# Softmax column sums folded from 128 to 64 partitions before the matmul that adds them up

## The chip, the cores and the metric

The kernel runs on one core of a Trainium2 chip. The metric is the time of one launch on the device in microseconds (us). Before the change it is 2754.04 us, the median of three runs (2751.36 to 2754.76).

## The reference

The reference is one transformer layer over x of shape (4, 1024, 512): attention with 16 heads of 128, in which each softmax is summed over its queries and then multiplied by V, a layer norm, a mixture of 32 experts beside a shared one, and a second layer norm. The part that the change touches is this:

```python
scores = jnp.einsum('bhqd,bhkd->bhqk', q, k) / jnp.sqrt(jnp.float32(D_HEAD))
probs = jax.nn.softmax(scores, axis=-1)
values = jnp.einsum('bhqk,bhkd->bhkd', probs, v)   # the sum over q of probs[q, k], times v[k]
values = values.transpose(0, 2, 1, 3).reshape(b, s, N_HEADS * D_HEAD)
out = jnp.einsum('bsf,fh->bsh', values, w_o)
```

## The kernel before

The attention goes through 64 heads (4 batches of 16), in pairs; a head has eight turns (t = 0 to 7), one for each 128 queries. In a turn TensorE computes 128 x 1024 scores (`scores`, 6 matmuls of 512 columns), VectorE their maximum, ScalarE the exponentials, and VectorE adds these, divided by their row sums, into `colsum` (128 x 1024). The matmuls take float32r operands, and each number goes in as a rounded high part and the low part that the rounding left; so the turns also carry the projections of the next head (12 matmuls in each of six turns), the output projection of the pair before (24 matmuls in each of the two others), and the splitting of weights and activations by ScalarE (high parts) and VectorE or GpSimd (low parts). The sum of `colsum` over its 128 partitions, spread to all partitions, is a matmul against a matrix of ones (`spread`); it comes in turn 2 of the next head, and in turn 3 VectorE multiplies V by it (`times_v`). Each engine works through its instructions in the order in which they stand, and the functions named `pair` give that order.

Of the kernel before, what the change touches and what calls it, by code (L numbers as in the profile page):

```python
# [6 lines left out]
F32R = mybir.dt.float32r  # L7
# [4 lines left out]
AX_X = mybir.AxisListType.X  # L12

P = 128
NB = 512
HI, LO = 0, 1

# [85 lines left out]
def layer(nc, ctx, calls, acc, out):  # L103
# [11 lines left out]
    M = B * H  # L115
# [80 lines left out]
    val = by_two(rows_b[:])  # L196
    with ExitStack() as own_ctx:
        colsum = sb("colsum", [P, S], of=own_ctx)
        cs = sb("cs", [P, 2, S], F32R, of=own_ctx)
        w_sb = sb("w_sb", [P, 2, 3, C, DH], F32R, of=own_ctx)  # L200
        wo_raw = sb("wo_raw", [P, 2, D], of=own_ctx)
        wo_sb = sb("wo_sb", [P, 2, 2, D], F32R, of=own_ctx)
        v_sb = sb("v_sb", [P, 2, S], of=own_ctx)
        val2 = sb("val2", [P, 2, 2, S], F32R, of=own_ctx)
        ones = sb("ones", [P, P], F32R, of=own_ctx)
        neg_max = sb("neg_max", [P, 2, 1], of=own_ctx)
        rowsum = sb("rowsum", [P, 2, 1], of=own_ctx)
        inv = sb("inv", [P, 2, 1], of=own_ctx)
    ones_f = rows_c[:, 0, 0:P]
    first_x = [x_raw.rearrange("p c t -> p (c t)")]  # L210
    for buf in (ex, val):
# [96 lines left out]
    in_y = [sem(f"in_y{j}") for j in range(T)]  # L308
    out_y = [sem(f"out_y{j}") for j in range(T)]
    pe_s, pe_g, pe_cs, pe_o = sem("pe_s"), sem("pe_g"), sem("pe_cs"), sem("pe_o")  # L310
    act_e, act_g, act_cs, act_val = sem("act_e"), sem("act_g"), sem("act_cs"), sem("act_val")
    act_w, act_wo, act_x = sem("act_w"), sem("act_wo"), sem("act_x")
    dve_m, dve_r, dve_p, dve_g = sem("dve_m"), sem("dve_r"), sem("dve_p"), sem("dve_g")
# [7 lines left out]
    out_a = {q: sem(f"out_a{q}") for q in (1, 2, 6, 7)}  # L321
    pool_k, pe_k, dve_k, act_wt = sem("pool_k"), sem("pe_k"), sem("dve_k"), sem("act_wt")
    act_s, dve_s, pool_s = sem("act_s"), sem("dve_s"), sem("pool_s")
    pool_i, pool_c = sem("pool_i"), sem("pool_c")
    ro_c, ln_c = sem("ro_c"), sem("ln_c")
    act_q, scaled, act_ln, po_c = sem("act_q"), sem("scaled"), sem("act_ln"), sem("po_c")
    pe_t, act_t, dve_t = sem("pe_t"), sem("act_t"), sem("dve_t")
# [305 lines left out]
    def _(pool):  # L633
# [9 lines left out]
        def lo_wo(m, r):  # L643
            on_pool.wait_ge(act_wo, m + 1)
            pool.tensor_tensor(wo_sb[:, r, LO], wo_raw[:, r], rounded(wo_sb[:, r, HI]), ALU.subtract)\  # L645
                .then_inc(pool_wo, 1)

        def lo_x(k):
            on_pool.wait_ge(act_x, k + 1)
            par, at = x_piece(k)  # L650
            for c in range(C):
                ins = pool.tensor_tensor(xt_part(par, LO, c, at, P), x_raw[:, c],  # L652
                                         rounded(xt_part(par, HI, c, at, P)), ALU.subtract)
            ins.then_inc(pool_x, 1)
# [18 lines left out]
        def pair(i):  # L673
            for s in range(2):
                n = 2 * i + s
                if s == 0 and not is_first(i):
                    lo_wo(n - 2, 0)
                if not is_last(i):
                    lo_w(n + 2, Q)
                if s == 0 and not is_first(i):  # L680
                    lo_wo(n - 1, 1)
                if not is_last(i):
                    lo_w(n + 2, K)
                if s == 0:
                    lo_x(T + i)
                if finished(i, s) is not None:
                    scale_x(finished(i, s))
                if not is_last(i):
                    lo_w(n + 2, V)
# [24 lines left out]
            link.step(pool.tensor_tensor(a, o_mv[:, i, at, 0], g, ALU.mult))  # L714
            pool.tensor_scalar(o_shift[:, i, at], a, -1.0, None, ALU.mult).then_inc(pool_o, 1)

        pool.memset(ident[:], 0.0).then_inc(pool_i, 1)
        pool.memset(every[:], 1.0).then_inc(pool_i, 1)
        pool.memset(rows_a_own[:, TT * D:], 0.0).then_inc(pool_c, 1)
        pool.memset(taken[:], 0.0).then_inc(pool_c, 1)  # L720
        pool.wait_ge(pool_i, 2)
        pool.affine_select(out=ident[:], in_=ident[:], compare_op=ALU.not_equal, fill=1.0, base=0,
                           pattern=[[-1, P]], channel_multiplier=1).then_inc(pool_c, 1)
        pool.affine_select(out=before[:], in_=every[:], compare_op=ALU.is_gt, fill=0.0, base=0,
# [55 lines left out]
    def _(act):  # L780
# [143 lines left out]
        def hi_g(m, par, g):  # L924
# [8 lines left out]
            else:  # L933
                if g == 0:
                    on_act.wait_ge(pe_s, T * (m - 1))
                act.activation(qk[:, par, r, HI, at], p_g[:, g % 2], ACT.Copy,  # L936
                               scale=SCALE if r == Q else 1.0).then_inc(act_g, 1)

        def hi_cs(m):
            on_act.wait_ge(dve_p, T * (m + 1))  # L940
            on_act.wait_ge(pe_cs, 2 * m)
            act.copy(cs[:, HI], colsum[:]).then_inc(act_cs, 1)

        def hi_val(m, r, i):
            on_act.wait_ge(dve_v, 2 * (m + 1))
# [10 lines left out]
        def pair(i):  # L956
            for s in range(2):
                n = 2 * i + s
                project = not (is_last(i) and s == 1)
                for t in range(T):  # L960
                    if t >= 1 and project and group_at(i, t - 1) is not None:
                        hi_g(n + 1, 1 - s, group_at(i, t - 1))
                    if t == 1 and not (is_first(i) and s == 0):
                        hi_cs(n - 1)
                    if s == 0 and not is_first(i):
                        if t == 1:
                            hi_wo(n - 2, 0, i)
                        if t == 2:
                            hi_val(n - 2, 0, i)
                        if t == 4:  # L970
                            hi_wo(n - 1, 1, i)
                        if t == 5:
                            hi_val(n - 1, 1, i)
                    if t in (3, 5, 7) and not is_last(i):
                        hi_w(n + 2, (t - 3) // 2)
                    if t == 6 and s == 0:
                        hi_x(T + i, H * (i >> 3) + 1)
                    if is_last(i) and s == 1 and t in LAST_HEAD_ROWS:
                        hi_t(0, LAST_HEAD_ROWS[t])
                        hi_t(0, LAST_HEAD_ROWS[t] + 1)  # L980
                    exp_tile(n, t)
                    if 1 <= t <= TT and finished(i, s) is not None:
                        read_x(finished(i, s), [t - 1])
                    if t == 7 and finished(i, s) is not None:
                        write_x(finished(i, s), range(2))
                    if t == 0 and written(i, s) is not None:
                        write_x(written(i, s), range(2, TT))
# [17 lines left out]
        hi_w(1, V)  # L1005
        pairs(act, pair)

        hi_cs(M - 1)
        sigmoid(0, 0)
        hi_wo(M - 2, 0, PAIRS)  # L1010
        hi_wo(M - 1, 1, PAIRS)
# [122 lines left out]
    def _(dve):  # L1134
# [193 lines left out]
        def add_tile(n, t):  # L1328

            tau = n * T + t  # L1330
            on_dve.wait_ge(act_e, tau + 1)
            dve.reciprocal(inv[:, t % 2], rowsum[:, t % 2]).then_inc(dve_r, 1)  # L1332
            on_dve.wait_ge(dve_r, tau + 1)
            if t == 0:
                on_dve.wait_ge(act_cs, n)
                on_dve.wait_ge(dve_cs, n)
                dve.tensor_scalar(colsum[:], ex[:, 0], inv[:, 0], None, ALU.mult).then_inc(dve_p, 1)
            else:
                on_dve.wait_ge(dve_p, tau)
                dve.scalar_tensor_tensor(out=colsum[:], in0=ex[:, t % 2], scalar=inv[:, t % 2],  # L1340
                                         in1=colsum[:], op0=ALU.mult, op1=ALU.add).then_inc(dve_p, 1)
# [7 lines left out]
                                     in1=rounded(qk[:, par, r, HI, at]),  # L1349
                                     op0=ALU.mult, op1=ALU.subtract).then_inc(dve_g, 1)  # L1350

        def lo_cs(m):
            on_dve.wait_ge(act_cs, m + 1)
            dve.tensor_tensor(cs[:, LO], colsum[:], rounded(cs[:, HI]), ALU.subtract).then_inc(dve_cs, 1)

        def times_v(m, par):
            on_dve.wait_ge(act_g, G * (m + 1))
# [19 lines left out]
        def pair(i):  # L1377
            for s in range(2):
                n = 2 * i + s
                project = not (is_last(i) and s == 1)  # L1380
                for t in range(T):
# [10 lines left out]
                    max_tile(n, t)  # L1392
                    if t == 0 and not (is_first(i) and s == 0):
                        add_tile(n - 1, T - 1)
                    if 1 <= t <= 4 and project:
                        lo_g(n + 1, 1 - s, t - 1)
                    if t == 1 and not (is_first(i) and s == 0):
                        lo_cs(n - 1)
                    if t == 3 and not (is_first(i) and s == 0):
                        times_v(n - 1, 1 - s)  # L1400
                    if s == 0 and not is_first(i):
# [22 lines left out]
        add_tile(M - 1, T - 1)  # L1424
        add_y(PAIRS - 1, 6)
        add_y(PAIRS - 1, 7)
        lo_cs(M - 1)
        times(0, 0)
        times_v(M - 1, 1)
        lo_val(M - 2, 0)  # L1430
# [13 lines left out]
        tt(r_sb[:, :, LO], r_raw[:], rounded(r_sb[:, :, HI]), ALU.subtract).then_inc(dve_s, 1)  # L1444
        times(0, 3)
        lo_hidden(0, 3)
        dve.wait_ge(pool_c, 6)
        dve.wait_ge(in_b, 16)
        lo_t(2, 0)
        lo_t(2, 1)  # L1450
# [152 lines left out]
    def _(pe):  # L1603
        on_pe = Since(pe)

        def turn(c, j, late=False):
# [11 lines left out]
                rows = rows_buf[q]  # L1618

            if t == 0 and j < 2:  # L1620
                on_pe.wait_ge(pool_c, 6)
                on_pe.wait_ge(act_g, G * M)
                on_pe.wait_ge(dve_g, 4 * M)
            elif t == 1 and j < 2:
# [182 lines left out]

        def spread(m):

            on_pe.wait_ge(dve_cs, m + 1)  # L1810
            for half in range(HALVES):
                at = slice(half * NB, half * NB + NB)
                for part in (HI, LO):
                    ins = pe.matmul(p_o[:, half], ones[:], cs[:, part, at],  # L1814
                                    start=(part == HI), stop=(part == LO))
                ins.then_inc(pe_cs, 1)

        def out_tile(i, j):
# [13 lines left out]
        def pair(i):  # L1832
            for s in range(2):
                n = 2 * i + s
                batch_par = ((i + s) >> 3) & 1
                for t in range(T):
                    scores(n, s, t)
                    if t == 0 and not (is_last(i) and s == 1):
                        on_pe.wait_ge(pool_x, T * (((i + s) >> 3) + 1))
                    g = group_at(i, t)  # L1840
                    if g is not None and not (is_last(i) and s == 1):
                        project(n + 1, 1 - s, g, batch_par)
                    if t == 2 and not (is_first(i) and s == 0):

                        if not is_first(i):
                            on_pe.wait_ge(dve_y, T * (i - 1) if s == 0 else T * (i - 1) + 4)
                        spread(n - 1)
                    if t >= 6 and not is_first(i):
                        if t == 6:
                            on_pe.wait_ge(dve_v, 2 * n)  # L1850
# [16 lines left out]

        gate_up(0, 1)
        pe.wait_ge(dve_y, T * (PAIRS - 1))
        spread(M - 1)  # L1870
        gate_up(0, 2)
        pe.wait_ge(dve_v, 2 * M)
        for j in range(T):
# [174 lines left out]
```

## Time and profile before

| what | us |
|---|---|
| median of three runs | 2754.04 |
| the profiled execution | 2753.52 |
| its span | 2751.8 |
| PE busy (99% of the span) | 2730.4 |
| PEld busy (82%) | 2262.2 |
| DVE busy (79%) | 2162.6 |
| ACT busy (51%) | 1407.3 |
| POOL busy (24%) | 655.0 |

In the 300 us from 800 to 1100 us, in the middle of the attention, PE is busy 300.00 us, DVE 255.15, ACT 156.63 and POOL 59.85, at a granted TensorE clock of 1.00. In the 300 us from 500 to 800 us, which holds heads in which a layer norm of finished rows goes on beside the attention, they are 299.81, 259.72, 173.17 and 70.54. The chain of work that ended last lies on PE for 96% of the span.

PE is TensorE, and PEld its weight loads, which overlap its matmuls; DVE is VectorE, ACT is ScalarE, POOL is GpSimd. Busy time is a union of intervals: matmuls overlap one another, so the spacing of two matmuls is shorter than the duration of one. L with a number is a line of the kernel.

### The profile page before, as it was taken

Reading aid. Unit: us, or ns where it says so; the run is one execution under the profiler, and the core shown is the slowest. Engines: PE = TensorE matmul, PEld = TensorE weight load, DVE = VectorE, ACT = ScalarE, POOL = GpSimd, SP = SyncE. Lnnn points to the kernel's source line nnn. Section 1 sums busy time; section 2 is a strip of 40 time slices with the busy share of each in tenths; the row PEclk is TensorE's granted clock in tenths of the full one; section 3 lists DMA queues with packets and bytes.
Section 4 is the critical chain, followed back from the end, with each engine's and each line's share of the span. In section 5 each row is a group of like instructions: output and inputs, shape, how many; then the busy total and the mean of one; then the engine's idle time right before and its main releaser. Section 6 shows DMA issues by size and latency. Waiting matters only on the chain.

```text
span 2751.8 us, 41729 instructions
## 1 busy us (share of the span) xinstructions
PE 2730.4 (99%) x13008; PEld 2262.2 (82%) x13008; DVE 2162.6 (79%) x3193; ACT 1407.3 (51%) x2501; POOL 655.0 (24%) x690
## 2 busy tenths in 40 slices
PE   9999999999999999999999999999999999999998
PEld 7888888888888888888888888888888788888887
DVE  5988888888888888888888888888888787533346
ACT  5555555566555555665555557555555532244434
POOL 2221112222111211222112212212221110266520
PEclk9999999999999999999999999999999999999999
DMA  3111111113111111131111112211111231288954
GB/s 119 39 35 35 37 34 34 34 34 115 35 34 34 34 35 41 33 112 35 35 38 34 34 34 65 80 38 34 34 34 35 85 119 42 88 251 248 256 161 153
DMA packets 209639, 193.51 MB, mean 70 GB/s; under 512 B 14620, under 2 KB 162076, under 8 KB 209552
## 3 DMA queue, kind: packets, MB, share of 16 engines
q1 hardware_dynamic: 199056, 180.47, 20.7%
q0 software_dynamic: 10496, 12.02, 2.3%
q8 instruction: 38, 0.62, 0.1%
q14 instruction: 49, 0.40, 0.0%
HBM read 166.41 MB, written 36.18 MB: 74 GB/s over the span
## 4 chain that ended last, share of the span: by engine, by line
PE 96%; DVE 3%; issue 1%; ACT 1%; DMA 0%; DVEq 0%; ACTq 0%
PE banks L1789 37%; PE banks L1804 25%; PE banks L1827 13%; PE banks L1711 6%; PE banks L1760 5%; PE banks L1773 3%; PE banks L1720 2%; PE banks L1814 2%; PE banks L1635 1%; PE banks L1747 1%; DVE colsum L1340 1%; PE banks L1688 0%; PE banks L1659 0%; DVE neg_max L1325 0%; DVE rows_b L1363 0%
## 5 line engine op out<-in xcount | busy, mean ns | idle before, releaser
L1789 PE MATMUL banks<-xt,w_sb 128*128 (+1 forms) x4608 | 1109.1, 390 | 6.6 <-DVE xt L1419 6.6
L953 ACT ACTIVATE rows_a<-banks,neg_max 128x1024 f32<-128x1024 f32 x512 | 572.4, 1118 | 891.1 <-DVE neg_max L1325 890.7
L1789 PEld LDWEIGHTS banks<-xt,w_sb 128*128 128x128 f32 x4608 | 866.6, 188 | 187.4 <-POOL w_sb L640 6.6
L1325 DVE TENSOR_REDUCE neg_max<-banks 128x1 f32<-128x1024 f32 x512 | 625.9, 1222 | 282.5 <-PE banks L1804 279.6
L1804 PE MATMUL banks<-qk 128*128 128x512 f32 x3072 | 780.5, 390 | 0.5 <-ACT rows_a L953 0.5
L1804 PEld LDWEIGHTS banks<-qk 128*128 128x128 f32 x3072 | 576.9, 188 | 121.5 <-ACT rows_a L953 1.7
L1340 DVE SCALAR_TENSOR_TENSOR colsum<-rows_a,inv,colsum 128x1024 f32<-128x1024 f32 x448 | 586.8, 1310 | 18.8 <-DVE inv L1332 1.5
L640 POOL TENSOR_TENSOR w_sb<-raws,w_sb 128x512 fp32r<-128x512 f32 x192 | 257.9, 1343 | 1197.8 <-ACT w_sb L907 1197.8
L1827 PE MATMUL banks<-wo_sb,val 128*128 128x512 f32 x1536 | 372.1, 391 | 0.6 <-DVE y_sb L1375 0.6
L1827 PEld LDWEIGHTS banks<-wo_sb,val 128*128 128x128 f32 x1536 | 285.9, 188 | 67.3 <-DVE y_sb L1375 8.0
L645 POOL TENSOR_TENSOR wo_sb<-wo_raw,wo_sb 128x512 fp32r<-128x512 f32 x64 | 96.7, 1512 | 415.1 <-ACT wo_sb L913 415.1
L1711 PE MATMUL banks<-xt 128*128 128x512 f32 x768 | 184.4, 396 | 0.4 <-DVE rows_c L1304 0.4
L936 ACT ACTIVATE qk<-banks 128x512 fp32r<-128x512 f32 x256 | 152.7, 597 | 58.9 <-PE banks L1789 58.9
L1347 DVE SCALAR_TENSOR_TENSOR qk<-banks,qk 128x512 fp32r<-128x512 f32 x256 | 174.4, 681 | 5.6 <-ACT qk L936 5.6
L1711 PEld LDWEIGHTS banks<-xt 128*128 128x128 f32 x768 | 144.4, 190 | 31.0 <-issue 0.9
L1375 DVE TENSOR_TENSOR y_sb<-y_sb,banks 128x512 f32<-128x512 f32 x256 | 163.9, 680 | 4.1 <-PE banks L1827 4.0
L907 ACT CAST w_sb<-raws 128x512 fp32r<-128x512 f32 x192 | 118.1, 615 | 2.0 <-DMA raws<-in_w_qkv 2.0
L704 POOL DMA_INDIRECT acc_rows<-rows_b,who x64 | 94.1, 1471 | 87.1 <-DMA acc_rows<-rows_b,who 43.7
L880 ACT ACTIVATE rows_b<-banks,slot_w 80x512 f32<-80x512 f32 x64 | 43.6, 684 | 124.4 <-PE banks L1773 78.7
L1368 DVE TENSOR_TENSOR val<-rows_b,val 128x1024 fp32r<-128x1024 f32 x64 | 100.9, 1577 | 0.9 <-ACT val L947 0.9
L652 POOL TENSOR_TENSOR xt<-raws,xt 128x128 f32 (+1 forms) x128 | 80.7, 662 | 83.4 <-ACT xt L921 83.4
L1320 DVE TENSOR_TENSOR ehb<-ehf,ehb 128x320 fp32r<-128x320 f32 x32 | 15.7, 492 | 106.2 <-ACT ehb L875 106.2
(191 smaller groups left out, 2279.9 us busy)
## 6 DMA issues: line engine op xcount, KB each, us to landing
raws<-in_w_qkv SPq DMA_DIRECT2D x192, 256.0 KB, 2.9
wo_raw<-in_w_o SPq DMA_DIRECT2D x64, 256.0 KB, 2.8
y_sb<-in_x SPq DMA_DIRECT2D x32, 256.0 KB, 4.0
raw_own<-in_w_gate SPq DMA_DIRECT2D x16, 512.0 KB, 5.5
raw_own<-in_w_up SPq DMA_DIRECT2D x16, 512.0 KB, 5.7
raw_own<-in_w_down SPq DMA_DIRECT2D x16, 512.0 KB, 7.0
raws<-in_xT SPq DMA_DIRECT2D x25, 256.0 KB, 3.0
x_wide<-y_sb SPq DMA_DIRECT2D x24, 256.0 KB, 3.6
```

What stands on the lines that cost most here:

```text
L640: pool.tensor_tensor(w_sb[:, LO, r], w_raw[:, r], rounded(w_sb[:, HI, r]), ALU.subtract)\
L936: act.activation(qk[:, par, r, HI, at], p_g[:, g % 2], ACT.Copy, scale=SCALE if r == Q else 1.0).then_inc(act_g, 1)
L953: act.activation(ex[:, t % 2], p_s[:, t % 2], ACT.Exp, bias=neg_max[:, t % 2], accum_out=rowsum[:, t % 2]).then_inc(act_e, 1)
L1325: dve.tensor_reduce(neg_max[:, t % 2], p_s[:, t % 2], AX_X, ALU.max, negate=True)\
L1340: dve.scalar_tensor_tensor(out=colsum[:], in0=ex[:, t % 2], scalar=inv[:, t % 2], in1=colsum[:], op0=ALU.mult, op1=ALU.add).then_inc(dve_p, 1)
L1347: dve.scalar_tensor_tensor(out=qk[:, par, r, LO, at], in0=p_g[:, g % 2], scalar=SCALE if r == Q else 1.0, in1=rounded(qk[:, par, r, HI, at ...
L1375: dve.tensor_tensor(y_sb[:, j], y_sb[:, j], p_o[:, j % 2], ALU.add).then_inc(dve_y, 1)
L1711: ins = pe.matmul(p_f(f % 2, r), s_gu[:, a, k, at], parts[:, PARTS_OF[u], b, k], start=(k == 0 and (a, b) == PASSES[0]), stop=(k == KC - 1 ...
L1760: ins = pe.matmul(expert_hidden(e, r)[:, ic * C_SLOTS:(ic + 1) * C_SLOTS], gate_up_of(e)[:, r, k, cols(ic)], exT[:, e % 2, k], start=(k == ...
L1789: ins = pe.matmul(p_g[:, g % 2], w_sb[:, a, r, c], xt_part(batch_par, b, c, half * NB, NB), start=(c == 0 and (a, b) == PASSES[0]), stop=( ...
L1804: ins = pe.matmul(p_s[:, t % 2, keys], qk[:, par, Q, a, at], qk[:, par, K, b, keys], start=((a, b) == PASSES[0]), stop=((a, b) == PASSES[-1]))
L1827: ins = pe.matmul(p_o[:, j % 2], val2[:, r, a, at], wo_sb[:, r, b], start=(r == 0 and (a, b) == PASSES[0]), stop=(r == 1 and (a, b) == PAS ...
```

## The change

The high part of the column sums no longer covers 128 partitions with the low part beside it. ScalarE copies the upper 64 partitions of `colsum` to the lower ones (`folded`), VectorE adds the lower 64 to it, ScalarE rounds the sum twice, once into each half of `cs`, and GpSimd subtracts what the rounding kept and writes the low part over the lower half. One matmul of 128 rows for each half of the keys then takes the place of two. `spread` now stands in turn 3, behind the scores of that turn, and no longer at the end of turn 2. The last head keeps the old form, with its low part in a weight buffer that is free by then.

```diff
--- before.py
+++ after.py
@@ -12,6 +12,7 @@
 AX_X = mybir.AxisListType.X
 
 P = 128
+HP = P // 2
 NB = 512
 HI, LO = 0, 1
 
@@ -196,7 +197,8 @@
     val = by_two(rows_b[:])
     with ExitStack() as own_ctx:
         colsum = sb("colsum", [P, S], of=own_ctx)
-        cs = sb("cs", [P, 2, S], F32R, of=own_ctx)
+        cs = sb("cs", [P, S], F32R, of=own_ctx)
+        folded = sb("folded", [HP, S], of=own_ctx)
         w_sb = sb("w_sb", [P, 2, 3, C, DH], F32R, of=own_ctx)
         wo_raw = sb("wo_raw", [P, 2, D], of=own_ctx)
         wo_sb = sb("wo_sb", [P, 2, 2, D], F32R, of=own_ctx)
@@ -206,6 +208,7 @@
         neg_max = sb("neg_max", [P, 2, 1], of=own_ctx)
         rowsum = sb("rowsum", [P, 2, 1], of=own_ctx)
         inv = sb("inv", [P, 2, 1], of=own_ctx)
+    last_lo = w_sb[:, HI].rearrange("p r c f -> p (r c f)")[:, 0:S]
     ones_f = rows_c[:, 0, 0:P]
     first_x = [x_raw.rearrange("p c t -> p (c t)")]
     for buf in (ex, val):
@@ -308,6 +311,7 @@
     in_y = [sem(f"in_y{j}") for j in range(T)]
     out_y = [sem(f"out_y{j}") for j in range(T)]
     pe_s, pe_g, pe_cs, pe_o = sem("pe_s"), sem("pe_g"), sem("pe_cs"), sem("pe_o")
+    pool_cs = sem("pool_cs")
     act_e, act_g, act_cs, act_val = sem("act_e"), sem("act_g"), sem("act_cs"), sem("act_val")
     act_w, act_wo, act_x = sem("act_w"), sem("act_wo"), sem("act_x")
     dve_m, dve_r, dve_p, dve_g = sem("dve_m"), sem("dve_r"), sem("dve_p"), sem("dve_g")
@@ -321,7 +325,7 @@
     out_a = {q: sem(f"out_a{q}") for q in (1, 2, 6, 7)}
     pool_k, pe_k, dve_k, act_wt = sem("pool_k"), sem("pe_k"), sem("dve_k"), sem("act_wt")
     act_s, dve_s, pool_s = sem("act_s"), sem("dve_s"), sem("pool_s")
-    pool_i, pool_c = sem("pool_i"), sem("pool_c")
+    pool_c = sem("pool_c")
     ro_c, ln_c = sem("ro_c"), sem("ln_c")
     act_q, scaled, act_ln, po_c = sem("act_q"), sem("scaled"), sem("act_ln"), sem("po_c")
     pe_t, act_t, dve_t = sem("pe_t"), sem("act_t"), sem("dve_t")
@@ -645,6 +649,11 @@
             pool.tensor_tensor(wo_sb[:, r, LO], wo_raw[:, r], rounded(wo_sb[:, r, HI]), ALU.subtract)\
                 .then_inc(pool_wo, 1)
 
+        def lo_cs(m):
+
+            on_pool.wait_ge(act_cs, 3 * m + 2)
+            pool.tensor_tensor(cs[0:HP], folded[:], rounded(cs[0:HP]), ALU.subtract).then_inc(pool_cs, 1)
+
         def lo_x(k):
             on_pool.wait_ge(act_x, k + 1)
             par, at = x_piece(k)
@@ -675,6 +684,8 @@
                 n = 2 * i + s
                 if s == 0 and not is_first(i):
                     lo_wo(n - 2, 0)
+                if not (is_first(i) and s == 0):
+                    lo_cs(n - 1)
                 if not is_last(i):
                     lo_w(n + 2, Q)
                 if s == 0 and not is_first(i):
@@ -714,11 +725,11 @@
             link.step(pool.tensor_tensor(a, o_mv[:, i, at, 0], g, ALU.mult))
             pool.tensor_scalar(o_shift[:, i, at], a, -1.0, None, ALU.mult).then_inc(pool_o, 1)
 
-        pool.memset(ident[:], 0.0).then_inc(pool_i, 1)
-        pool.memset(every[:], 1.0).then_inc(pool_i, 1)
+        pool.memset(ident[:], 0.0).then_inc(pool_c, 1)
+        pool.memset(every[:], 1.0).then_inc(pool_c, 1)
         pool.memset(rows_a_own[:, TT * D:], 0.0).then_inc(pool_c, 1)
         pool.memset(taken[:], 0.0).then_inc(pool_c, 1)
-        pool.wait_ge(pool_i, 2)
+        pool.wait_ge(pool_c, 4)
         pool.affine_select(out=ident[:], in_=ident[:], compare_op=ALU.not_equal, fill=1.0, base=0,
                            pattern=[[-1, P]], channel_multiplier=1).then_inc(pool_c, 1)
         pool.affine_select(out=before[:], in_=every[:], compare_op=ALU.is_gt, fill=0.0, base=0,
@@ -936,10 +947,24 @@
                 act.activation(qk[:, par, r, HI, at], p_g[:, g % 2], ACT.Copy,
                                scale=SCALE if r == Q else 1.0).then_inc(act_g, 1)
 
+        def upper_cs(m):
+
+            on_act.wait_ge(dve_p, T * (m + 1))
+            on_act.wait_ge(pool_cs, m)
+            act.copy(folded[:], colsum[HP:P]).then_inc(act_cs, 1)
+
         def hi_cs(m):
-            on_act.wait_ge(dve_p, T * (m + 1))
+            on_act.wait_ge(dve_cs, m + 1)
             on_act.wait_ge(pe_cs, 2 * m)
-            act.copy(cs[:, HI], colsum[:]).then_inc(act_cs, 1)
+            act.copy(cs[0:HP], folded[:]).then_inc(act_cs, 1)
+
+        def hi_upper_cs(m):
+            act.copy(cs[HP:P], folded[:]).then_inc(act_cs, 1)
+
+        def hi_last_cs():
+            on_act.wait_ge(dve_p, T * M)
+            on_act.wait_ge(pe_cs, 2 * (M - 1))
+            act.copy(cs[:], colsum[:]).then_inc(act_cs, 1)
 
         def hi_val(m, r, i):
             on_act.wait_ge(dve_v, 2 * (m + 1))
@@ -958,10 +983,14 @@
                 n = 2 * i + s
                 project = not (is_last(i) and s == 1)
                 for t in range(T):
+                    if t == 1 and not (is_first(i) and s == 0):
+                        upper_cs(n - 1)
+                    if t == 2 and not (is_first(i) and s == 0):
+                        hi_cs(n - 1)
                     if t >= 1 and project and group_at(i, t - 1) is not None:
                         hi_g(n + 1, 1 - s, group_at(i, t - 1))
-                    if t == 1 and not (is_first(i) and s == 0):
-                        hi_cs(n - 1)
+                    if t == 2 and not (is_first(i) and s == 0):
+                        hi_upper_cs(n - 1)
                     if s == 0 and not is_first(i):
                         if t == 1:
                             hi_wo(n - 2, 0, i)
@@ -1005,7 +1034,7 @@
         hi_w(1, V)
         pairs(act, pair)
 
-        hi_cs(M - 1)
+        hi_last_cs()
         sigmoid(0, 0)
         hi_wo(M - 2, 0, PAIRS)
         hi_wo(M - 1, 1, PAIRS)
@@ -1332,7 +1361,6 @@
             dve.reciprocal(inv[:, t % 2], rowsum[:, t % 2]).then_inc(dve_r, 1)
             on_dve.wait_ge(dve_r, tau + 1)
             if t == 0:
-                on_dve.wait_ge(act_cs, n)
                 on_dve.wait_ge(dve_cs, n)
                 dve.tensor_scalar(colsum[:], ex[:, 0], inv[:, 0], None, ALU.mult).then_inc(dve_p, 1)
             else:
@@ -1349,9 +1377,16 @@
                                      in1=rounded(qk[:, par, r, HI, at]),
                                      op0=ALU.mult, op1=ALU.subtract).then_inc(dve_g, 1)
 
-        def lo_cs(m):
-            on_dve.wait_ge(act_cs, m + 1)
-            dve.tensor_tensor(cs[:, LO], colsum[:], rounded(cs[:, HI]), ALU.subtract).then_inc(dve_cs, 1)
+        def fold_cs(m):
+            on_dve.wait_ge(act_cs, 3 * m + 1)
+            on_dve.wait_ge(dve_p, T * (m + 1))
+            dve.tensor_tensor(folded[:], folded[:], colsum[0:HP], ALU.add).then_inc(dve_cs, 1)
+
+        def lo_last_cs():
+            on_dve.wait_ge(act_cs, 3 * M - 2)
+            on_dve.wait_ge(pe_g, G * M)
+            on_dve.wait_ge(pool_w, 3 * M)
+            dve.tensor_tensor(last_lo, colsum[:], rounded(cs[:]), ALU.subtract).then_inc(dve_cs, 1)
 
         def times_v(m, par):
             on_dve.wait_ge(act_g, G * (m + 1))
@@ -1392,10 +1427,10 @@
                     max_tile(n, t)
                     if t == 0 and not (is_first(i) and s == 0):
                         add_tile(n - 1, T - 1)
+                    if t == 1 and not (is_first(i) and s == 0):
+                        fold_cs(n - 1)
                     if 1 <= t <= 4 and project:
                         lo_g(n + 1, 1 - s, t - 1)
-                    if t == 1 and not (is_first(i) and s == 0):
-                        lo_cs(n - 1)
                     if t == 3 and not (is_first(i) and s == 0):
                         times_v(n - 1, 1 - s)
                     if s == 0 and not is_first(i):
@@ -1424,7 +1459,7 @@
         add_tile(M - 1, T - 1)
         add_y(PAIRS - 1, 6)
         add_y(PAIRS - 1, 7)
-        lo_cs(M - 1)
+        lo_last_cs()
         times(0, 0)
         times_v(M - 1, 1)
         lo_val(M - 2, 0)
@@ -1444,7 +1479,7 @@
         tt(r_sb[:, :, LO], r_raw[:], rounded(r_sb[:, :, HI]), ALU.subtract).then_inc(dve_s, 1)
         times(0, 3)
         lo_hidden(0, 3)
-        dve.wait_ge(pool_c, 6)
+        dve.wait_ge(pool_c, 8)
         dve.wait_ge(in_b, 16)
         lo_t(2, 0)
         lo_t(2, 1)
@@ -1618,7 +1653,7 @@
                 rows = rows_buf[q]
 
             if t == 0 and j < 2:
-                on_pe.wait_ge(pool_c, 6)
+                on_pe.wait_ge(pool_c, 8)
                 on_pe.wait_ge(act_g, G * M)
                 on_pe.wait_ge(dve_g, 4 * M)
             elif t == 1 and j < 2:
@@ -1807,12 +1842,18 @@
 
         def spread(m):
 
-            on_pe.wait_ge(dve_cs, m + 1)
+            on_pe.wait_ge(pool_cs, m + 1)
+            on_pe.wait_ge(act_cs, 3 * m + 3)
             for half in range(HALVES):
                 at = slice(half * NB, half * NB + NB)
-                for part in (HI, LO):
-                    ins = pe.matmul(p_o[:, half], ones[:], cs[:, part, at],
-                                    start=(part == HI), stop=(part == LO))
+                pe.matmul(p_o[:, half], ones[:], cs[:, at], start=True, stop=True).then_inc(pe_cs, 1)
+
+        def spread_last():
+            on_pe.wait_ge(dve_cs, M)
+            for half in range(HALVES):
+                at = slice(half * NB, half * NB + NB)
+                for part, of in ((HI, cs[:]), (LO, last_lo)):
+                    ins = pe.matmul(p_o[:, half], ones[:], of[:, at], start=(part == HI), stop=(part == LO))
                 ins.then_inc(pe_cs, 1)
 
         def out_tile(i, j):
@@ -1835,16 +1876,15 @@
                 batch_par = ((i + s) >> 3) & 1
                 for t in range(T):
                     scores(n, s, t)
+                    if t == 3 and not (is_first(i) and s == 0):
+                        if not is_first(i):
+                            on_pe.wait_ge(dve_y, T * (i - 1) if s == 0 else T * (i - 1) + 4)
+                        spread(n - 1)
                     if t == 0 and not (is_last(i) and s == 1):
                         on_pe.wait_ge(pool_x, T * (((i + s) >> 3) + 1))
                     g = group_at(i, t)
                     if g is not None and not (is_last(i) and s == 1):
                         project(n + 1, 1 - s, g, batch_par)
-                    if t == 2 and not (is_first(i) and s == 0):
-
-                        if not is_first(i):
-                            on_pe.wait_ge(dve_y, T * (i - 1) if s == 0 else T * (i - 1) + 4)
-                        spread(n - 1)
                     if t >= 6 and not is_first(i):
                         if t == 6:
                             on_pe.wait_ge(dve_v, 2 * n)
@@ -1867,7 +1907,7 @@
 
         gate_up(0, 1)
         pe.wait_ge(dve_y, T * (PAIRS - 1))
-        spread(M - 1)
+        spread_last()
         gate_up(0, 2)
         pe.wait_ge(dve_v, 2 * M)
         for j in range(T):
```

## Rows read from the trace of the kernel before

**Rows 1.** Groups of instructions on PE, whole span: busy us, mean ns | idle.

```profile
L1814 PE MATMUL banks<-cs,ones 128*128 128x512 f32 x256 | 68.8, 390 | 0.0
```

**Rows 2.** Timeline, turns 0 to 3 of one head: start us, duration us, engine, line.

```profile
...
1025.63 1.28 DVE L1340 SCALAR_TENSOR_TENSOR colsum<-rows_a,inv,colsum 128x1024 f32<-128x1024 f32 x1
...
1027.43 1.04 ACT L942 CAST cs<-colsum 128x1024 fp32r<-128x1024 f32 x1
...
1028.30 1.23 DVE L1325 TENSOR_REDUCE neg_max<-banks 128x1 f32<-128x1024 f32 x1 [1.38 <-PE banks L1804]
...
1029.07 1.30 POOL L645 TENSOR_TENSOR wo_sb<-wo_raw,wo_sb 128x512 fp32r<-128x512 f32 x1 [8.66 <-ACT wo_sb L913]
...
1030.03 1.41 DVE L1354 TENSOR_TENSOR cs<-colsum,cs 128x1024 fp32r<-128x1024 f32 x1
...
1034.90 1.07 PE L1814 MATMUL banks<-cs,ones 128*128 128x512 f32 x4
...
1035.80 1.52 PE L1804 MATMUL banks<-qk 128*128 128x512 f32 x6
```

## The prediction

> Where the change acts TensorE sets the pace: it is busy for all 300 us of the stretch from 800 to 1100 us, at the full granted clock, and the sum matmuls never waited [rows 1]. So a matmul taken out shortens the time by its spacing, as long as what feeds the remaining ones comes in time.
>
> Taken out are two of four matmuls in 63 heads. From the start of the four to the start of the next scores are 0.90 us, 0.225 us for each [rows 2], so 63 x 2 x 0.225 = 28 us go. VectorE gets an addition for a subtraction, about even. ScalarE gets two more copies of 1.04 us in each head and GpSimd one subtraction; both have idle time.
>
> The new chain has to end before the matmul. The column sums are complete at 1026.91 [rows 2]. ScalarE copies until about 1027.98; VectorE finishes its maximum at 1029.53 and the fold by about 1030.8; ScalarE rounds until about 1031.9. GpSimd's 512 elements in each partition took 1.30 us, so 1024 take about 2.6 us, until 1034.5. Turn 3's scores start at 1034.90 and six matmuls at 0.225 us bring the new place to 1036.25: 1.7 us to spare. The second rounding, ready about 1033.5, is no nearer. In the six or so heads where ScalarE also does the layer norm the chain can come out up to a microsecond late; I allow 2 us in all. That gives 2754 - 28 + 2 = 2728 us.
>
> The strongest way to the other side: if GpSimd's part, slowed beside VectorE, and ScalarE's delayed copies together run 3 us longer than I reckon, each sum matmul waits 1.3 us against 0.45 saved, and the time is about 2754 + 63 x 0.85 = 2808 us.
>
> I predict 2728 us, with a range of 2722 to 2740 us. Chances: faster by over 0.2% 0.89, within 0.2% 0.05, slower by over 0.2% 0.06.

## The result

| kernel | median us | runs |
|---|---|---|
| before, in the same comparison | 2753.46 | 5 (2751.36 to 2754.76) |
| after the change | 2739.55 | 5 (2737.77 to 2741.27) |

The ratio is 0.9951, with a 95% interval of 0.9938 to 0.9964: 13.9 us faster. The forecast was 2728 us within 2722 to 2740. The time lies inside the range, at its very end, and only half of the 28 us reckoned for the matmuls came.

The page of the changed kernel (section 1, and two groups of section 5: line, engine, operation, count | busy us, mean ns | idle before):

```profile
PE 2710.1 (99%) x12882; PEld 2234.7 (82%) x12882; DVE 2181.0 (80%) x3193; ACT 1525.1 (56%) x2627; POOL 842.8 (31%) x753
...
L655 POOL TENSOR_TENSOR cs<-folded,cs 64x1024 fp32r<-64x1024 f32 x63 | 157.6, 2501 | 412.7 <-ACT cs L959 412.7
...
L1383 DVE TENSOR_TENSOR folded<-folded,colsum 64x1024 f32<-64x1024 f32 x63 | 102.8, 1631 | 0.0
```

The groups by line of the changed kernel, for PE and ACT; the first line answers to [rows 1]:

```profile
L1849 PE MATMUL banks<-cs,ones 128*128 128x512 f32 x126 | 39.2, 392 | 1.1 <-issue 0.8
...
L959 ACT CAST cs<-folded 64x1024 fp32r<-64x1024 f32 x63 | 66.0, 1048 | 26.3 <-DVE folded L1383 26.3
L962 ACT CAST cs<-folded 64x1024 fp32r<-64x1024 f32 x63 | 66.0, 1048 | 1.6
L954 ACT COPY folded<-colsum 64x1024 f32<-64x1024 f32 x63 | 66.0, 1047 | 10.7 <-DVE colsum L1368 8.2
```

The matmuls of 63 heads went from 252 to 126, and those left waited 1.1 us in all. So the chain of five steps came in time nearly always. GpSimd's step took 2.50 us and each copy of ScalarE 1.05 us, as reckoned. The odd one is the fold on VectorE, its addition of the two halves of the column sums: 1.63 us in the mean, where the subtraction that it replaced had 1.30 us.

The timeline of the changed kernel in turns 1 to 3 of a head that begins a pair, the same head as in [rows 2]:

```profile
1019.20 1.05 ACT L954 COPY folded<-colsum 64x1024 f32<-64x1024 f32 x1 [0.27 <-DVE colsum L1368]
...
1020.47 1.22 DVE L1354 TENSOR_REDUCE neg_max<-banks 128x1 f32<-128x1024 f32 x1 [1.38 <-PE banks L1839]
...
1021.46 1.30 POOL L649 TENSOR_TENSOR wo_sb<-wo_raw,wo_sb 128x512 fp32r<-128x512 f32 x1 [8.88 <-ACT wo_sb L924]
1021.61 2.22 DVE L1383 TENSOR_TENSOR folded<-folded,colsum 64x1024 f32<-64x1024 f32 x1
...
1023.76 0.67 DVE L1375 SCALAR_TENSOR_TENSOR qk<-banks,qk 128x512 fp32r<-128x512 f32 x1
1023.94 1.05 ACT L959 CAST cs<-folded 64x1024 fp32r<-64x1024 f32 x1 [1.01 <-DVE folded L1383]
...
1024.49 3.04 PE L1824 MATMUL banks<-xt,w_sb 128*128 x12
...
1025.07 2.49 POOL L655 TENSOR_TENSOR cs<-folded,cs 64x1024 fp32r<-64x1024 f32 x1 [2.31 <-ACT cs L959]
...
1025.51 1.05 ACT L962 CAST cs<-folded 64x1024 fp32r<-64x1024 f32 x1
...
1026.58 1.05 ACT L972 CAST val<-rows_b 128x1024 fp32r<-128x1024 f32 x1
1027.37 1.52 PE L1839 MATMUL banks<-qk 128*128 128x512 f32 x6
...
1027.66 1.23 DVE L1403 TENSOR_TENSOR val<-rows_b,val 128x1024 fp32r<-128x1024 f32 x1 [0.64 <-ACT val L972]
...
1028.73 0.61 PE L1849 MATMUL banks<-cs,ones 128*128 128x512 f32 x2
```

GpSimd ends at 1027.56, 1.17 us ahead of the sum matmul at 1028.73. But the fold took 2.22 us: it began 0.15 us behind a subtraction of GpSimd and lasted until 1.07 us after its end. The low part of the projection (L1375) stands behind it and ends at 1024.43; TensorE's projection starts then, 12 matmuls that take 2.88 us from this start to the next instead of 2.72.

How long a head takes can be read from the starts of its first scores. The timeline of PE for the kernel before, at three heads that follow one another (the last row is cut off by the window):

```profile
1022.66 1.52 PE L1804 MATMUL banks<-qk 128*128 128x512 f32 x6
...
1056.32 1.52 PE L1804 MATMUL banks<-qk 128*128 128x512 f32 x6
...
1089.87 1.29 PE L1804 MATMUL banks<-qk 128*128 128x512 f32 x5
```

and for the changed kernel:

```profile
1014.83 1.52 PE L1839 MATMUL banks<-qk 128*128 128x512 f32 x6
...
1048.34 1.52 PE L1839 MATMUL banks<-qk 128*128 128x512 f32 x6
...
1081.43 1.52 PE L1839 MATMUL banks<-qk 128*128 128x512 f32 x6
```

The first head of a pair (even) took 33.66 us before and 33.51 after, the second (odd) 33.55 and 33.09. Read in this way for all heads but the first two and the last two, in every kernel that was run (means in us; heads are counted from 0, and "norm" are the three even heads 18, 34 and 50, which hold the first reads of a layer norm):

| kernel | 27 even | 30 odd | 3 norm |
|---|---|---|---|
| before | 33.67 | 33.55 | 34.03 |
| after | 33.50 | 33.09 | 35.67 |
| low part not multiplied, else as before | 33.22 | 33.09 | 33.80 |
| fold behind the projection's low part | 33.62 | 33.09 | 35.68 |
| GpSimd's order turned | 34.49 | 33.09 | 36.59 |
| layer norm later | 33.50 | 33.09 | 34.09 |
| fold behind, and values copied first | 33.24 | 33.09 | 35.35 |
| GpSimd's other subtraction cut | 33.22 | 33.09 | 35.71 |

The odd heads gained the full 0.45 us of two matmuls. The even ones gained 0.17, 0.29 less, and the norm heads lost 1.64. So 27 x 0.29 = 8 us and 3 x 2.09 = 6 us are missing of 28.

### The profile page after: what moved, and what is told of

Its sections match the earlier page's. It is cut to its first block, busy times and chain, and to the rows that moved or that the text cites. A ratio compares the mean times of both kernels' runs of the same rounds, so it can differ in the third digit from the quotient of the medians.

```text
span 2737.8 us, 41944 instructions
## 1 busy us (share of the span) xinstructions
PE 2710.1 (99%) x12882; PEld 2234.7 (82%) x12882; DVE 2181.0 (80%) x3193; ACT 1525.1 (56%) x2627; POOL 842.8 (31%) x753
## 4 chain that ended last, share of the span: by engine, by line
PE 94%; DVE 3%; issue 1%; ACT 1%; DMA 0%; DVEq 0%; ACTq 0%
PE banks L1824 37%; PE banks L1839 24%; PE banks L1868 13%; PE banks L1746 5%; PE banks L1795 5%; PE banks L1808 3%; PE banks L1755 3%; PE banks L1849 1%; PE banks L1670 1%; PE banks L1782 1%; DVE colsum L1368 1%; PE banks L1723 0%; DVE neg_max L1354 0%; PE banks L1694 0%; ACT val L972 0%
## 5 line engine op out<-in xcount | busy, mean ns | idle before, releaser
L1824 PEld LDWEIGHTS banks<-xt,w_sb 128*128 128x128 f32 x4608 | 864.2, 188 | 196.3 <-DVE qk L1375 10.4
L1368 DVE SCALAR_TENSOR_TENSOR colsum<-rows_a,inv,colsum 128x1024 f32<-128x1024 f32 x448 | 610.9, 1364 | 17.9
L644 POOL TENSOR_TENSOR w_sb<-raws,w_sb 128x512 fp32r<-128x512 f32 x192 | 281.7, 1467 | 666.8 <-ACT w_sb L918 666.1
L1868 PEld LDWEIGHTS banks<-wo_sb,val 128*128 128x128 f32 x1536 | 285.7, 188 | 73.2 <-DVE y_sb L1410 11.4
L655 POOL TENSOR_TENSOR cs<-folded,cs 64x1024 fp32r<-64x1024 f32 x63 | 157.6, 2501 | 412.7 <-ACT cs L959 412.7
L649 POOL TENSOR_TENSOR wo_sb<-wo_raw,wo_sb 128x512 fp32r<-128x512 f32 x64 | 103.5, 1618 | 369.9 <-ACT wo_sb L924 369.9
L1375 DVE SCALAR_TENSOR_TENSOR qk<-banks,qk 128x512 fp32r<-128x512 f32 x256 | 174.0, 680 | 8.3 <-ACT qk L947 7.8
L947 ACT ACTIVATE qk<-banks 128x512 fp32r<-128x512 f32 x256 | 150.9, 589 | 33.5 <-PE banks L1824 33.5
L1410 DVE TENSOR_TENSOR y_sb<-y_sb,banks 128x512 f32<-128x512 f32 x256 | 163.8, 679 | 4.1 <-PE banks L1868 4.0
L1383 DVE TENSOR_TENSOR folded<-folded,colsum 64x1024 f32<-64x1024 f32 x63 | 102.8, 1631 | 0.0
```

What stands on the lines that cost most here:

```text
L644: pool.tensor_tensor(w_sb[:, LO, r], w_raw[:, r], rounded(w_sb[:, HI, r]), ALU.subtract)\
L655: pool.tensor_tensor(cs[0:HP], folded[:], rounded(cs[0:HP]), ALU.subtract).then_inc(pool_cs, 1)
L1375: dve.scalar_tensor_tensor(out=qk[:, par, r, LO, at], in0=p_g[:, g % 2], scalar=SCALE if r == Q else 1.0, in1=rounded(qk[:, par, r, HI, at ...
L1410: dve.tensor_tensor(y_sb[:, j], y_sb[:, j], p_o[:, j % 2], ALU.add).then_inc(dve_y, 1)
L1824: ins = pe.matmul(p_g[:, g % 2], w_sb[:, a, r, c], xt_part(batch_par, b, c, half * NB, NB), start=(c == 0 and (a, b) == PASSES[0]), stop=( ...
L1868: ins = pe.matmul(p_o[:, j % 2], val2[:, r, a, at], wo_sb[:, r, b], start=(r == 0 and (a, b) == PASSES[0]), stop=(r == 1 and (a, b) == PAS ...
```

## The experiments

Each ratio is against the kernel before in the same comparison: 2753.94 us for the first four kernels, 2754.40 us for the last two.

**The saving alone (high_only).** The kernel before, with the second of the two matmuls left out.

```diff
-                for part in (HI, LO):
-                    ins = pe.matmul(p_o[:, half], ones[:], cs[:, part, at],
-                                    start=(part == HI), stop=(part == LO))
+                for part in (HI,):
+                    ins = pe.matmul(p_o[:, half], ones[:], cs[:, part, at], start=True, stop=True)
```

> The kernel before with the matmul of the low part of the column sums left out in every head but the last; the copies and subtractions stay, so the sums lose their low part. First theory: TensorE sets the pace in all of the attention and two matmuls less in each of 63 heads are worth their full spacing, 63 x 0.45 = 28 us, so 2725 us against 2753.5, and the measured gain of 14 us of the change is this less waits that the change brought. Rival: the other engines hold the turns back too, so that a matmul taken out is worth only half; then about 2739 us.

The cut took all 64 heads, the last included. It measured 2724.74 us against 2753.94 (ratio 0.9896, 0.9881 to 0.9911), 29.2 us less; 64 x 0.45 = 29. Even and odd heads each lost 0.45 us. (The three norm heads lost 0.23 us.) A matmul less is worth its full spacing in 57 heads of 60; the rival falls. The missing 14 us are waits that the rest of the change brought.

**The fold behind the low part (low_first).**

```diff
-                    if t == 1 and not (is_first(i) and s == 0):
-                        fold_cs(n - 1)
                     if 1 <= t <= 4 and project:
                         lo_g(n + 1, 1 - s, t - 1)
+                    if t == 1 and not (is_first(i) and s == 0):
+                        fold_cs(n - 1)
```

> The changed kernel with one order turned back: in turn 1 VectorE makes the low part of the projection first and the fold of the column sums behind it. First theory: in 24 of the even heads TensorE waits 0.14 us in turn 2 for that low part, and its next matmuls come 0.16 us late in all, since a fold of 2.2 us beside GpSimd stands ahead of it; that is gone, 24 x 0.30 = 7 us, so about 2732.5 us and even heads of 33.2 instead of 33.5 us. Rival: the wait comes from ScalarE, whose new copy stands ahead of the high part of the projection; then the even heads stay at 33.5 us and the time at 2739.5 us.

It measured 2744.74 us (ratio 0.9968, 0.9956 to 0.9979), no faster than the change but some 5 us slower. Both theories missed. The chain of waits tells why. PEld's waits in the changed kernel (what waited, for what: us in all, times, longest):

```profile
PEld banks L1868 <- DVE y_sb L1410: 11.4, 29, 1.5
PEld banks L1824 <- DVE qk L1375: 10.4, 29, 0.4
```

and with the fold behind:

```profile
PEld banks L1868 <- DVE y_sb L1410: 21.2, 29, 1.5
```

The wait for the projection's low part (10.4 us) is gone, and the wait in turn 7, where an output projection needs an addition of VectorE (L1410; 8.0 us in the kernel before), grew by as much. VectorE was behind by then: in one even head, read from 1023.5 to 1051.9 us, its rows leave no idle time but a wait for ScalarE of 1.24 us. That row, and the same wait over the whole run:

```profile
1029.56 1.23 DVE L1403 TENSOR_TENSOR val<-rows_b,val 128x1024 fp32r<-128x1024 f32 x1 [1.24 <-ACT val L972]
...
DVE val L1403 <- ACT val L972: 40.5, 34, 1.5
```

In the changed kernel that wait is 25.6 us, in the kernel before 0.9. ScalarE's copy of the values stands behind the two new roundings of the column sums. (In this profile the part from the last head on took 613.6 us against 610.6, see the last section; that is 3 of the 5 us.)

**GpSimd's order turned (pool_order).**

```diff
-                if s == 0 and not is_first(i):
-                    lo_wo(n - 2, 0)
                 if not (is_first(i) and s == 0):
                     lo_cs(n - 1)
+                if s == 0 and not is_first(i):
+                    lo_wo(n - 2, 0)
```

> The changed kernel with GpSimd's order turned in the even heads: the low part of the column sums first, the low part of the output weights behind it, so that GpSimd is idle while VectorE folds. First theory: the fold takes 1.21 us in the even heads too, as it does in the odd ones, instead of 2.2 us, and the wait of TensorE in turn 2 goes, 7 us, so about 2732.5 us. Rival: it is the place of the fold or ScalarE's copy that makes the wait, and GpSimd has no part in it; then the fold or the wait stays and the time is 2739.5 us.

It measured 2768.64 us (ratio 1.0057, 1.0043 to 1.0070), 29 us slower than the change. Groups of VectorE:

```profile
L1368 DVE SCALAR_TENSOR_TENSOR colsum<-rows_a,inv,colsum 128x1024 f32<-128x1024 f32 x448 | 637.2, 1422 | 17.9
...
L1403 DVE TENSOR_TENSOR val<-rows_b,val 128x1024 fp32r<-128x1024 f32 x64 | 108.7, 1699 | 16.0 <-ACT val L972 16.0
...
L1383 DVE TENSOR_TENSOR folded<-folded,colsum 64x1024 f32<-64x1024 f32 x63 | 76.0, 1207 | 0.0
```

The fold took 1.21 us everywhere, as GpSimd's theory had it. But GpSimd's subtraction then fell beside the next operation of VectorE with two inputs in on-chip memory, the low part of the values: 1.70 us in the mean, 1.22 in the changed kernel. VectorE's additions into the column sums (L1368) took longer too, 637.2 us in all against 610.9. So the fold gave back 27 us of VectorE's time, and these two took 57. TensorE's waits for the output additions in turn 7 rose from 11.4 to 33.4 us:

```profile
PEld banks L1868 <- DVE y_sb L1410: 33.4, 29, 1.5
PEld banks L1824 <- DVE qk L1375: 19.4, 58, 0.9
```

That the fold is shortened was right and the time was missed: the longer operations were now at places where they cost more.

**The layer norm later (norm_later).**

```diff
-                    if 1 <= t <= TT and finished(i, s) is not None:
-                        read_x(finished(i, s), [t - 1])
-                    if t == 7 and finished(i, s) is not None:
+                    first = 3 if s == 0 else 1
+                    if first <= t < first + TT and finished(i, s) is not None:
+                        read_x(finished(i, s), [t - first])
+                    if s == 1 and t == 7 and finished(i, s) is not None:
                         write_x(finished(i, s), range(2))
-                    if t == 0 and written(i, s) is not None:
+                    if s == 0 and t == 0 and written(i, s) is not None:
                         write_x(written(i, s), range(2, TT))
+                    if s == 1 and t < 2 and written(i, s) is not None:
+                        write_x(written(i, s), range(2 * t, 2 * t + 2))
```

> The changed kernel with ScalarE's reads for the layer norm moved from turns 1 to 4 to turns 3 to 6 in the three heads that also hold the first turn of a pair (the writes that follow then come in the first two turns of the next head). First theory: these heads grew from 34.0 to 35.7 us because ScalarE has three copies and the layer norm in the same turns; apart, they take about 33.5 us, 3 x 2.1 = 6 us less, so about 2733 us. Rival: they grew because VectorE's additions into the column sums take longer beside GpSimd in turn 6; then they stay near 35.7 us and the time at 2739.5 us.

It measured 2735.48 us (ratio 0.9936, 0.9922 to 0.9949), and the norm heads fell from 35.67 to 34.09 us, 4.8 us in all, but not to the 33.5 expected. The timeline of the changed kernel in such a head (turns 1 to 3, then 6 and 7) shows what was there:

```profile
621.74 0.62 ACT L802 ACTIVATE rows_c<-y_sb 128x512 f32<-128x512 f32 x1
...
622.49 0.72 ACT L805 ACTIVATE rows_c<-y_sb,n_mean 128x512 f32<-128x512 f32 x1
...
623.21 1.03 ACT L959 CAST cs<-folded 64x1024 fp32r<-64x1024 f32 x1
...
624.76 1.05 ACT L962 CAST cs<-folded 64x1024 fp32r<-64x1024 f32 x1
...
625.84 1.05 ACT L972 CAST val<-rows_b 128x1024 fp32r<-128x1024 f32 x1
626.79 1.11 ACT L978 ACTIVATE rows_a<-banks,neg_max 128x1024 f32<-128x1024 f32 x1
626.92 1.23 DVE L1403 TENSOR_TENSOR val<-rows_b,val 128x1024 fp32r<-128x1024 f32 x1 [1.46 <-ACT val L972]
...
645.91 3.01 PE L1868 MATMUL banks<-wo_sb,val 128*128 128x512 f32 x12 [1.08 <-DVE y_sb L1410]
```

ScalarE works through from 621.74 to 627.90 without a pause, VectorE waits 1.46 us for it, is late from there on, and TensorE waits 1.08 us in turn 7. With the reads later the same wait was 0.69 us:

```profile
643.56 3.01 PE L1871 MATMUL banks<-wo_sb,val 128*128 128x512 f32 x12 [0.69 <-DVE y_sb L1413]
```

So 1.58 of the 2.09 us that these heads lost came from ScalarE's load; what the other 0.5 us are stays open. GpSimd's subtraction for the output weights had no part in it: with it cut (the last kernel below) these heads stayed at 35.71 us.

**Values copied first (val_first).** The kernel with the fold behind the low part, and in turn 2:

```diff
+                    if t == 2 and s == 0 and not is_first(i):
+                        hi_val(n - 2, 0, i)
                     if t == 2 and not (is_first(i) and s == 0):
                         hi_upper_cs(n - 1)
                     if s == 0 and not is_first(i):
                         if t == 1:
                             hi_wo(n - 2, 0, i)
-                        if t == 2:
-                            hi_val(n - 2, 0, i)
```

> The kernel with the fold behind the low part of the projection (2744.7 us; its even heads took 33.6 us, with a wait of 0.38 us in turn 7 for VectorE), and one more order turned: in turn 2 of the even heads ScalarE copies the values first and the second rounding of the column sums behind them. Theory of ScalarE: VectorE fell behind since it idled 1.24 us for that copy; it comes 1.05 us earlier, so the wait in turn 7 goes, even heads take 33.2 us and the whole 27 x 0.4 = 11 us less, about 2734 us. Rival, GpSimd: VectorE's subtraction then falls beside GpSimd's low part of the column sums and is stretched by as much as it starts earlier; the even heads stay at 33.6 us and the time at 2744 us.

It measured 2731.22 us (ratio 0.9914, 0.9898 to 0.9931), 13.5 us less than with the fold moved alone, and the even heads took 33.24 us. VectorE's wait for the values and PEld's wait in turn 7:

```profile
DVE val L1403 <- ACT val L972: 3.8, 6, 1.0
...
PEld banks L1868 <- DVE y_sb L1410: 11.1, 29, 1.5
```

The rival's collision did come. The subtraction, ready earlier, ran beside GpSimd, and took 2.10 us:

```profile
1022.20 2.40 POOL L655 TENSOR_TENSOR cs<-folded,cs 64x1024 fp32r<-64x1024 f32 x1 [2.31 <-ACT cs L959]
...
1023.58 2.10 DVE L1403 TENSOR_TENSOR val<-rows_b,val 128x1024 fp32r<-128x1024 f32 x1
```

So 0.88 of the 1.24 us that VectorE had idled went into the longer subtraction; the rest was enough.

**GpSimd's other subtraction cut (small_wo).** The changed kernel, with the low part of half of the output weights kept old in 448 of 512 columns, in all pairs but one.

```diff
-            pool.tensor_tensor(wo_sb[:, r, LO], wo_raw[:, r], rounded(wo_sb[:, r, HI]), ALU.subtract)\
+            some = slice(0, D if r == 1 or (isinstance(m, int) and m == 0) else 64)
+            pool.tensor_tensor(wo_sb[:, r, LO, some], wo_raw[:, r, some], rounded(wo_sb[:, r, HI, some]), ALU.subtract)\
```

> The changed kernel (2739.55 us), with GpSimd's subtraction for the low part of the output weights of the even heads cut from 512 to 64 columns in all pairs but the second; the other columns keep an old low part. Theory of GpSimd: the fold then takes about 1.2 us in the even heads instead of 2.2, the wait in turn 2 goes and none takes its place, the even heads take 33.2 instead of 33.5 us, and the whole 27 x 0.3 = 8 us less, about 2731.5 us. Rival: the wait only moves from turn 2 to turn 7, as it did when the fold was put behind the projection, since VectorE is held by ScalarE's late copy of the values; the even heads stay at 33.5 us and the time at 2739.5 us.

It measured 2733.22 us (ratio 0.9919, 0.9902 to 0.9935), and the even heads took 33.22 us, all of the saving. Two groups of VectorE, and PEld's wait in turn 7:

```profile
L1404 DVE TENSOR_TENSOR val<-rows_b,val 128x1024 fp32r<-128x1024 f32 x64 | 100.4, 1569 | 16.7 <-ACT val L973 16.7
...
L1384 DVE TENSOR_TENSOR folded<-folded,colsum 64x1024 f32<-64x1024 f32 x63 | 77.0, 1223 | 0.0
...
PEld banks L1869 <- DVE y_sb L1411: 10.9, 29, 1.5
```

Nothing else in the order was changed, PEld's wait for the projection's low part fell from 10.4 to 0.6 us, and it did not move on to turn 7. So GpSimd's subtraction beside the fold is what cost the even heads of the changed kernel their 0.28 us. VectorE still waited 16.7 us for ScalarE's copy of the values, and the even heads lost nothing by it.

VectorE's low part of the values, though, took longer again: 1.57 us in the mean, against 1.22 in the changed kernel. In the kernel before it had taken 1.58:

```profile
L1368 DVE TENSOR_TENSOR val<-rows_b,val 128x1024 fp32r<-128x1024 f32 x64 | 100.9, 1577 | 0.9 <-ACT val L947 0.9
```

There the second of these subtractions in a pair took 2.08 us, beside a subtraction of GpSimd. So collisions of this kind were there before the change. It did away with one late in the even head, with which the even heads can still take 33.22 us, and made one of about the same length in turn 1, where TensorE soon needs VectorE's next result.

## Why the prediction held, and where 12 us were lost

The kernel works through its heads in pairs; even heads are the first of each pair, odd heads the second. The change is faster because TensorE sets the pace of the attention, and two of four matmuls less in 63 heads are worth their full spacing, 63 x 2 x 0.225 = 28 us. It gained only 13.9 us, 2753.46 to 2739.55, because VectorE fell behind in the even heads and TensorE then waited for it. In 27 of them the cause is GpSimd, which stretched VectorE's new addition from 1.2 to 2.2 us: with GpSimd's subtraction beside it cut, they won back all they had lost. In three, which also hold the reads of a layer norm, it is in the main ScalarE, with two more copies of the column sums in the same turns: with the reads two turns later they won back 1.58 of 2.09 us each.

The measured time lies 0.45 us inside the end of the range, and single executions went up to 2741.27 us, beyond it. That it lies inside is luck, not reckoning: 2 us were allowed for waits, and they took 14; the time was caught by the width of the range.

- **TensorE sets the pace, and a matmul less shortens the time by 0.225 us: right.** With the second matmul left out of the old kernel and nothing else changed the time fell from 2753.94 to 2724.74 us, and of the 60 heads read, all but the three with a layer norm's reads lost 0.45 us; those three lost 0.23.
- **The new chain of five steps ends before its matmul: right.** ScalarE copies half of the column sums, VectorE adds the other half, ScalarE rounds, GpSimd subtracts, and TensorE sums. 1.7 us to spare were reckoned and 1.17 us measured in one even head. GpSimd's step took 2.50 us for 2.6 reckoned, a copy of ScalarE 1.05 for 1.04. The sum matmuls waited 1.1 us in the whole run. The way in which the time was to come out slower, a wait of 1.3 us at each of them, did not happen.
- **"VectorE gets an addition for a subtraction, about even": this step failed.** The addition took 1.21 us in the odd heads and 2.2 in the even ones, where GpSimd made the low part of the output weights at that moment (1.30 us, begun 0.15 us earlier); the old subtraction came later, beside the end of it, and took 1.41 us. The page of the Trainium skill "SBUF — State Buffer", section "Who interferes with whom", states that a VectorE instruction with two inputs in SBUF, the on-chip memory, contends with a GpSimd instruction that reads SBUF, and, of VectorE's two-port modes, that the engine that issues first holds the shared ports for the whole instruction while the other is blocked. If that holds here too, an addition that alone takes 1.21 us should end 1.2 us after GpSimd (an estimate); it ended 1.07 us after, so the trace agrees to 0.14 us. With GpSimd's subtraction cut to 64 columns the addition took 1.22 us in the mean, the even heads fell from 33.50 to 33.22 us, and the kernel took 2733.22 us. VectorE's busy time rose by only 18 us, 2162.6 to 2181.0: before the change another of its subtractions had been stretched to 2.08 us in these heads, later on, and in the changed kernel it took 1.22. What counts is the place of the stretched operation.
- **The chain was followed to the sum matmul only: the second fault.** VectorE's addition had been put ahead of the low part of the projection, and TensorE waited for that in turn 2 (10.4 us over the run by the weight loads). Yet turning these two round was no cure. With the addition put behind, it took 1.6 us in the even heads instead of 2.2 and that wait was gone, but another, for VectorE's output additions in turn 7, grew from 11.4 to 21.2 us; the kernel took 2744.74 us. In one even head VectorE was busy 30.8 of 33.5 us with the change, and with the addition put behind it waited 40.5 us over the run for ScalarE's copy of the values (25.6 us with the change alone, 0.9 before it), which stood behind the new roundings. With this copy put first as well, the kernel took 2731.22 us. "Both have idle time", as was said of ScalarE and GpSimd, was true of their sums, not of turns 1 and 2.
- **2 us for the heads with a layer norm: too small by 4.** Three of them grew from 34.03 to 35.67 us where 33.58 were due by the reckoning, 6.3 us in all. (With the second matmul left out of the old kernel they took 33.80.) ScalarE had the norm's reads, the copies of the column sums and that of the values in the same two turns. With the reads two turns later these heads took 34.09 us and the kernel 2735.48 us; what the other 0.5 us are stays open.

So 28.4 - 7.8 (27 even heads by 0.29 us) - 6.3 (three norm heads by 2.09) = 14.3 us, against 13.9 in the traces from the first scores of the first head to those of the last, and 13.9 by the medians.

What the late copy of the values costs by itself isn't settled. With GpSimd's subtraction cut, VectorE still waited 16.7 us for it and the even heads lost nothing; with the addition put behind the projection's low part, taking the wait away won them back (33.62 to 33.24 us), though GpSimd stretched two of VectorE's operations there. So the two are no costs to be added; it may be one shortage of room on VectorE, but no run shows that. The values copied first with the addition left in its place was not run, nor both cures in one kernel with the norm's reads moved as well.

## What to carry to other kernels

Price an operation that moves to GpSimd, or that VectorE runs at another moment, by what runs beside it: look in the timeline for overlaps of GpSimd with VectorE operations that take two inputs from on-chip memory. A collision that costs nothing late in a stage can cost at once where the next engine waits for the result. An engine that is 80% busy in the mean can have no room at all in one stage; follow the order of its work there, also behind the chain that the change is about. And when a wait is removed, look where it went before calling it the cause: here one came back in turn 7 with nothing gained, and only kernels in which VectorE itself was held up less won the time back.

## What the runs showed of the hardware that was not expected

Where VectorE took two inputs from on-chip memory, it and GpSimd nearly took turns: an addition of 1.21 us that began 0.15 us behind a subtraction of GpSimd ended 1.07 us after it. Moving GpSimd's work did not remove that. With two of its subtractions exchanged VectorE's addition fell from 1.63 to 1.21 us in the mean, but its next subtraction rose from 1.22 to 1.70 and its 448 additions into the column sums from 610.9 to 637.2 us in all, and the kernel took 29 us more.

A copy on ScalarE of 64 x 1024 elements took 1.05 us and one of 128 x 1024 took 1.04: folding to 64 partitions made ScalarE's copies no shorter.

Behind the attention the granted TensorE clock was not the same in all kernels, though nothing was changed there. The windows of the kernel with the later layer norm (stretch: length, busy us of PE, PEld, DVE, ACT, POOL, then the clock):

```profile
2200.00:2220.00 20.00, 19.89 (x167) 16.94 (x167) 17.33 (x73) 5.73 (x13) 1.83 (x2) 1.00 0.50 165
2220.00:2240.00 20.00, 20.00 (x108) 17.37 (x108) 17.49 (x68) 12.14 (x27) 3.85 (x16) 0.83 0.02 5
```

and of the changed kernel:

```profile
2220.00:2240.00 20.00, 18.99 (x147) 16.37 (x146) 17.41 (x69) 9.42 (x23) 4.20 (x16) 1.00 0.12 44
```

For a part of the stretch the clock was at the lower of its two levels, 1.2 instead of 2.4 GHz, right behind 20 us in which TensorE was busy for 19.89. From the start of the last head to the last matmul it took 613.4 us there and 610.6 in the changed kernel, so differences of 3 us between kernels can come from it, and the times of the heads are the firmer measure. One kernel's executions differ in the same way: the changed kernel took 2737.77 us at a mean clock of 0.999 and 2741.27 at 0.997. From 2120 to 2200 us both of these kernels had a lowered clock in their means too, 0.96 to 0.97, while the kernel with the values copied first had 1.00 from 2120 to 2300 us. Why the clock fell in one and not in the other is open.
